# A convolution kept in PSUM and a reordered mixer step, in an adaLN block with an SSM mixer and routed experts

**Trace summary.** The page is one execution under the profiler, slowest core; times in us unless marked ns, Lnnn a source line. Parts: engine busy times, 40 slices in busy tenths (PEclk is TensorE's granted clock), DMA queues, the critical chain, the costliest instruction groups (busy, mean ns, idle before and its releaser), DMA issues. The chain is left out here.

```text
span 6411.1 us, 109995 instructions
## 1 busy us (share of the span) xinstructions
PE 5781.9 (90%) x28797; PEld 4345.1 (68%) x28798; DVE 3957.1 (62%) x10033; ACT 2733.7 (43%) x5780; POOL 3763.9 (59%) x2980
## 2 busy tenths in 40 slices
PE   2888888888888888888859999999999999999899
PEld 0556555565565565565548888888788888888787
DVE  1888888888888888888834444444344444444355
ACT  1555555555555555555513333333333333333322
POOL 0466666666666666666645555555555555555477
PEclk8899999999999999999979999999999999999999
DMA  9243343333343333333348887887877777887687
GB/s 351 107 124 119 106 131 120 111 130 107 117 136 105 119 125 105 122 122 105 129 123 194 196 217 173 213 196 175 228 155 176 186 164 179 211 214 196 106 269 256
DMA packets 338146, 1028.39 MB, mean 160 GB/s; under 512 B 55060, under 2 KB 59412, under 8 KB 337124
## 3 DMA queue, kind: packets, MB, share of 16 engines
q1 hardware_dynamic: 175512, 669.44, 30.3%
q0 software_dynamic: 145568, 321.56, 25.7%
q10 hardware_dynamic: 16816, 34.37, 1.4%
HBM read 580.45 MB, written 444.74 MB: 160 GB/s over the span
## 5 line engine op out<-in xcount | busy, mean ns | idle before, releaser
L1324 POOL DMA_INDIRECT acc_dram<-y_e,ids x576 | 907.9, 1576 | 1115.6 <-ACT y_e L1397 680.3
L1205 PE MATMUL bank<-w_hi,x_hi 128*128 (+1 forms) x2560 | 1058.0, 413 | 0.0
L1205 PE MATMUL bank<-w_hi,x_lo 128*128 (+1 forms) x2560 | 1002.3, 392 | 0.0
L1205 PE MATMUL bank<-w_lo,x_hi 128*128 (+1 forms) x2560 | 1001.5, 391 | 0.0
L938 DVE SCALAR_TENSOR_TENSOR acc<-raw,conv_w,acc 128x128 f32<-128x128 f32 x1920 | 820.3, 498 | 7.3 <-ACT acc L665 7.3
L602 POOL DMA_INDIRECT list_dram<-tok_id,pos x512 | 633.3, 1237 | 155.9 <-issue 154.6
L1415 DVE TENSOR_TENSOR h_lo<-bank,h_hi 128x256 fp32r<-128x256 f32 x576 | 243.5, 423 | 753.5 <-ACT h_hi L1386 746.8
L1397 ACT ACTIVATE y_e<-bank,xg_e 128x512 f32<-128x512 f32 x576 | 396.4, 688 | 693.4 <-PE bank L1205 649.1
L1316 POOL DMA_INDIRECT xg_e<-h_dram,ids x576 | 572.0, 993 | 195.0 <-issue 174.1
L1391 ACT ACTIVATE th_f<-bank 128x256 f32<-128x256 f32 x576 | 221.3, 384 | 1017.6 <-PE bank L1205 964.1
L770 PE MATMUL bank<-xn_t,w_in 128*128 128x128 f32 x5120 | 590.5, 277 | 66.4 <-ACT xn_t L644 66.4
(11 more groups left out here) (248 smaller groups left out, 10997.2 us busy)
## 6 DMA issues: line engine op xcount, KB each, us to landing
hi_dram<-w_hi_m SPq DMA_DIRECT2D x130, 768.0 KB, 7.4
lo_dram<-w_raw SPq DMA_DIRECT2D x130, 768.0 KB, 8.8
w_hi<-hi_dram SPq DMA_DIRECT2D x130, 768.0 KB
w_lo<-lo_dram SPq DMA_DIRECT2D x130, 768.0 KB
w_raw<-in_w_experts_dram SPq DMA_DIRECT2D x128, 768.0 KB
acc_dram<-zeros ACTq DMA_DIRECT2D x2, 16640.0 KB, 102.5
acc_c<-acc_dram SPq DMA_DIRECT2D x128, 256.0 KB, 3.5
h_dram<-h SPq DMA_DIRECT2D x64, 288.0 KB
```

The source lines that it names most:

```text
L1205: last = nc.tensor.matmul(acc, a, b, start=(i == 0), stop=(i == len(terms) - 1))
L1324: pool.indirect_dma_start(acc_dram[r % NACC], bass.IndirectOffsetOnAxis(ap=ids[:, r:r + 1], axis=0), y[:, r % YSLOTS, :], None, compute_op ...
```

**Old kernel.**

| what | value |
|---|---|
| median of 3 runs | 6409.36 us (6405.9 to 6409.71) |
| the profiled execution | 6412.97 us, span 6411.1 us |
| TensorE matmul busy over the span | 5781.9 us (90%) |
| VectorE, GpSimd, ScalarE busy | 3957.1, 3763.9, 2733.7 us |
| mean granted TensorE clock | 0.951 |
| stretch 400 to 3200 us: TensorE, VectorE, ScalarE, GpSimd busy | 2442.33, 2429.49, 1451.91, 1858.00 us |
| stretch 3400 to 6300 us: the same | 2866.66, 1188.05, 1069.31, 1586.24 us |

**Reference program.**

```python
zxbcdt = einsum('bld,ed->ble', xn, in_proj_w)   # z 1024, xBC 1280, dt 16
pad = jnp.pad(xBC, ((0, 0), (DC - 1, 0), (0, 0)))              # DC = 4 taps
conv = sum(pad[:, k:k + l, :] * conv_w[:, k] for k in range(DC)) + conv_b
xBC = conv * sigmoid(conv)                       # xs 1024, B 128, C 128
y = _ssd(xh * dt[..., None], dt * A, Bm, Cm)     # chunks of 128 tokens
y = (y + D * xh) * (z * sigmoid(z))
x1 = x + gate * einsum('bld,ed->ble', y * rsqrt(mean(y * y) + EPS) * gnorm_w, out_proj_w)
```

**Modification.**

`raw` goes away. Input activations `xn_t` are kept three tokens wider (131), with the last three of the chunk before in front, so that each block's matmul gives 131 tokens, and all ten blocks stay in four PSUM half banks (groups of 3, 3, 3 and 1). ScalarE's first tap and VectorE's other three read them there. The masked decay factor `gm` also stays in PSUM, where it is computed in place. On TensorE the transposes of xbc go from the head of the step to the end of the step before, the transposes of xn ahead of the `rows` matmuls, the diagonal part of y ahead of its off-diagonal part, and the off-diagonal part waits for all taps. On VectorE the router's steps go ahead of y, and the state's sum behind two sums of y. On GpSimd the gated residual row `xg` is computed one step later, at the head of the step, `x2s` behind the first normalisation, and the list entries ahead of the root for `r2`. `gz` has two buffers. The core of the diff:

```diff
+        xn_t = sb("xn_t", [P, KD, TAPS - 1 + P])
...
+        def group(g):
+            return range(3 * g, min(3 * g + 3, NE))
+        def raw_of(i):
+            return half((1, 0, 6, 7)[i // 3])[:, i % 3 * (OLD + P):(i % 3 + 1) * (OLD + P)]
...
+                    if f is not None:
+                        at_least(pool, S["x1_done"], f - 1)
+                        pool.wait_ge(S["h_done"], f + 1)
+                        nc.gpsimd.tensor_tensor(xg[:, 1 - p, :], h[:], modrow(G_A, f), ALU.mult).then_inc(S["xg_half"], 1)
+                        pool.wait_ge(S["xg_half"], f + 1)
+                        pool.wait_ge(x_in[1 - p], 16 * (f // 2 + 1))
+                        nc.gpsimd.tensor_tensor(xg[:, 1 - p, :], xg[:, 1 - p, :], xin[:, 1 - p, :], ALU.add).then_inc(S["xg_done"], 1)
...
+                        pool.wait_ge(S["x1s_done"], c + 1)
+                        pool.wait_ge(S["exps"], c + 1)
+                        at_least(pool, S["states_ps"], c)
+                        nc.gpsimd.tensor_tensor(heads(x2s[:]), heads(x1s[:]), per_head(eacs[:, 2 * NH:3 * NH]),
+                                                ALU.mult).then_inc(S["x2s_done"], 1)
...
+                    if f is not None:
+                        act.wait_ge(S["xnT_ps"], f + 1)
+                        act.wait_ge(S["carry"], f + 1)
+                        nc.scalar.copy(xn_t[:, :, OLD:], half(0).rearrange("p (k t) -> p k t", k=KD)).then_inc(S["xnT_sb"], 1)
...
-                        act.wait_ge(S["xbc_ps"], 3 * f + g + 1)
-                        n = (4, 4, 2)[g]
-                        nc.scalar.copy(raw[:, 1 - p, 4 * g:4 * g + n, TAPS - 1:],
-                                       half(1 - g % 2)[:, 0:n * P].rearrange("p (n t) -> p n t", n=n)).then_inc(S["raw_sb"], 1)
...
-                        act.wait_ge(S["raw_sb"], 3 * f + g + 1)
+                        act.wait_ge(S["xbc_ps"], XGROUPS * f + g + 1)
...
-                        for i in range(4 * g, min(4 * g + 4, NE)):
-                            last = nc.scalar.activation(acc[:, i, :], raw[:, 1 - p, i, 0:P], ACT.Identity,
...
+                            last = nc.scalar.activation(acc[:, i, :], raw_of(i)[:, 0:P], ACT.Identity,
                                                         bias=conv_b[:, i:i + 1], scale=conv_w[:, i, 0:1])
                         last.then_inc(S["tap0"], 1)
...
-                        pe.wait_ge(S["xbc_done"], c + 1)
-                        at_least(pe, S["rank_done"], c - 1)
-                        at_least(pe, S["yadd_done"], c)
-                        for i in range(KI):
-                            last = nc.tensor.transpose(bank[1][:, i * P:(i + 1) * P], xbc[:, p, i, :], ident[:])
...
+                    if f is not None:
+                        pe.wait_ge(S["xr_done"], f + 1)
+                        at_least(pe, S["gz_done"], 2 * f - 1)
+                        for k in range(KD):
+                            last = nc.tensor.transpose(half(0)[:, k * P:(k + 1) * P], xr[:, k * P:(k + 1) * P], ident[:])
+                        last.then_inc(S["xnT_ps"], 1)
...
+                        at_least(pe, S["rank_done"], c - 1)
...
-                        at_least(pe, S["gz_done"], 2 * f)
-                        for g in range(3):
-                            if g == 2:
-                                pe.wait_ge(S["raw_sb"], 3 * f + 1)
-                            for i in range((4, 4, 2)[g]):
-                                m = DI + (4 * g + i) * P
-                                for k in range(KD):
-                                    last = nc.tensor.matmul(half(1 - g % 2)[:, i * P:(i + 1) * P], w_in[:, k, m:m + P],
-                                                            xn_t[:, k, :], start=(k == 0), stop=(k == KD - 1))
-                            if g == 2:
-                                for k in range(KD):
-                                    last = nc.tensor.matmul(half(1)[:, 2 * P:2 * P + NH], xn_t[:, k, :],
-                                                            w_in[:, k, DIN - NH:DIN], start=(k == 0), stop=(k == KD - 1))
-                            last.then_inc(S["xbc_ps"], 1)
...
-                        pe.wait_ge(S["l_exp"], 2 * c + 1)
+                        pe.wait_ge(S["btok_sb"], c + 1)
+                        pe.wait_ge(S["small_sb"], c + 1)
+                    if f is not None:
+                        pe.wait_ge(S["xnT_sb"], f + 1)
+                        at_least(pe, S["gz_done"], 2 * f)
+                        for g in range(XGROUPS):
+                            if g == 2 and c is not None:
+                                pe.wait_ge(S["l_exp"], 2 * c + 1)
+                            if g == 3 and t is not None:
+                                transposes()
+                            for i in group(g):
+                                m = DI + i * P
+                                for k in range(KD):
+                                    last = nc.tensor.matmul(raw_of(i), w_in[:, k, m:m + P],
+                                                            xn_t[:, k, :], start=(k == 0), stop=(k == KD - 1))
+                            if g == XGROUPS - 1:
+                                for k in range(KD):
+                                    last = nc.tensor.matmul(half(7)[:, 2 * P:2 * P + NH], xn_t[:, k, OLD:],
+                                                            w_in[:, k, DIN - NH:DIN], start=(k == 0), stop=(k == KD - 1))
+                            last.then_inc(S["xbc_ps"], 1)
+                    if f is None and t is not None:
+                        transposes()
+                    if t is not None:
+                        pe.wait_ge(S["h2T_sb"], t + 1)
+                        if c is not None:
+                            pe.wait_ge(S["m_done"], 2 * c + 2)
+                        for k in range(KD):
+                            last = nc.tensor.matmul(half(4)[:, RT:RT + EXPERTS], h2_t[:, k, :], w_router[:, k, :],
+                                                    start=(k == 0), stop=(k == KD - 1))
+                        last.then_inc(S["rt_ps"], 1)
+                    if c is not None:
+                        pe.wait_ge(S["x1s_done"], c + 1)
+                        pe.wait_ge(S["m_done"], 2 * c + 2)
+                        for hh in range(NH):
+                            last = nc.tensor.matmul(bank[1][:, hh * HD:(hh + 1) * HD], lm[:, hh * P:(hh + 1) * P],
+                                                    x1s[:, hh * HD:(hh + 1) * HD], start=True, stop=True)
+                        last.then_inc(S["ydiag_ps"], 1)
+                    if c is not None:
+                        if f is None:
+                            pe.wait_ge(S["l_exp"], 2 * c + 1)
+                        else:
+                            pe.wait_ge(S["taps"], XGROUPS * (f + 1))
+                            pe.wait_ge(S["dt_raw"], f + 1)
                         at_least(pe, S["state_done"], c)
                         for j in range(2):
                             last = nc.tensor.matmul(bank[3][:, j * 512:(j + 1) * 512], xbc[:, p, 9, :],
                                                     state[:, j * 512:(j + 1) * 512], start=True, stop=True)
                         last.then_inc(S["yoff_ps"], 1)
...
-                            pe.wait_ge(S["raw_sb"], 3 * f + 2 + j)
-                            if j == 1:
-                                pe.wait_ge(S["dt_raw"], f + 1)
+                            pe.wait_ge(S["taps"], XGROUPS * f + 2 - j)
...
-                            pe.wait_ge(S["yadd_done"], c + 1)
-                        nc.tensor.matmul(half(2)[:, 0:EXPERTS], tri_bf[:], picked[:], start=True, stop=True)
-                        nc.tensor.matmul(half(2)[:, EXPERTS:2 * EXPERTS], ones_bf[:], picked[:], start=True, stop=True).then_inc(S["rank_ps"], 1)
+                            pe.wait_ge(S["yoff_sb"], c + 1)
...
+                    if f is not None:
+                        pe.wait_ge(S["xbc_done"], f + 1)
+                        at_least(pe, S["rank_done"], f - 2)
+                        at_least(pe, S["yadd_done"], f)
+                        for i in range(KI):
+                            last = nc.tensor.transpose(bank[1][:, i * P:(i + 1) * P], xbc[:, 1 - p, i, :], ident[:])
+                        last.then_inc(S["xtok_ps"], 1)
...
                 def step(e, f, c, t, q, p, ws):
+                    if f is not None:
+                        at_least(dve, S["z_ps"], 2 * f)
...
-                    if f is not None:
-                        at_least(dve, S["raw_sb"], 3 * f)
-                        ts(raw[:, 1 - p, :, 0:TAPS - 1], raw[:, p, :, P:P + TAPS - 1], col(starts, f), None,
...
                             tt(heads(lm[:, j * DI:(j + 1) * DI], 8, P), heads(lm[:, j * DI:(j + 1) * DI], 8, P),
-                               gm[:].unsqueeze(1).to_broadcast([P, 8, P]), ALU.mult).then_inc(S["m_done"], 1)
```

(137 more changed lines are left out.)

59 lines of the change are left out of this document (9 added, 50 removed).

**Estimate beforehand.** TensorE was to become the bound: 41.5 less 2.3 plus 0.2, given as 39.5 us, and 3 us of waits made 42.5 us a step, 5 less; over 62 steps about 300 us less, 6110 us, range 6030 to 6250.

**Outcome.** New time over old: 0.943, so faster.

The changed kernel takes 6043.52 us (median of four runs; 6040.05 to 6045.38) against 6409.47 us: a ratio of 0.943, 95% interval [0.9413, 0.9446], 366 us less. All of it lies in the mixer: from VectorE's last product of y to the end it is 3195.8 us before and 3194.1 after. That product runs 64 times in each trace, from 216.4 to 3215.3 us before and from 205.1 to 2846.7 us after. A step went from 47.60 to 41.93 us (difference over 63); 63 steps give 357 us, and the first step is reached 11 us earlier.

What follows compares the result with a forecast made beforehand.

Steps and rivals of the forecast that it cites:

- the waits: Mixer step: 3 us a step left for waits that remain or appear, on top of TensorE's busy time.
- who pays: VectorE beside GpSimd: ops with both inputs in SBUF look blocked while GpSimd computes; VectorE then needs 36.6 us a step.
- the router's order: VectorE: router before y brings the picks early, so TensorE's 2.9 us idle until they arrive goes.
- the lm product: VectorE: with a PSUM input it falls from 1.89 to 1.3 us, saving 1.2 us over two uses a step.
- the taps shrink: VectorE: read from PSUM at about 0.3 us each, 30 taps take 9 us instead of 12.7, 3.7 us less.
- TensorE as the bound: Mixer step: TensorE needs 39.5 us and VectorE 36.6 us, so TensorE becomes the bound.
- The new wait for all taps: TensorE, off-diagonal part: its wait for all taps should end about when the diagonal part does.
- the clock: TensorE's output projection: 2.3 us a step slower than the z projection, put down to a lower clock after the idle.

**Why the prediction was right, and where its steps missed.**

**Result.** The forecast was 6110 us within 6030 to 6250; measured were 6043.52 us, near the lower end. Direction and range held, and the gain was 366 us where about 300 were forecast. The forecast added up a step of TensorE: 39.5 us busy (its own terms give 39.4) and 3 us of waits, 42.5 in all. Measured were 39.5 and 2.4, 41.9 in all, so the mis-sized term is the waits. Besides, the first step was reached 11 us earlier, which was not in the sum. The account behind the sum missed in three places (what the taps' fall is owed to, who pays for the blocking, what the router's order is worth), so it is in part luck that the sum came out near.

**Main cause.** VectorE ops with both inputs in SBUF and GpSimd's elementwise ops shut each other out, and the change moved one input of the taps and of the lm products (the masked decay factor gm times lm, 1024 columns each) to PSUM. With the taps' input alone put back in SBUF (read from a weight tile) the changed kernel took 6340.32 us: 297 of the 366 us were lost, and all other parts of the change together gave 69. In that run a GpSimd product of 1.27 us took 6.97, and TensorE waited 2.2 us a step for GpSimd's product x2s and 2.2 for y, against none and 1.7 with the taps in PSUM. With five of GpSimd's long ops cut to 16 columns the same swap cost 52 us (5957.94 against 5906.35), and a tap took 340 ns from SBUF and 335 from PSUM, so the price is the meeting with GpSimd's work and not the second input. The decay factor gm alone put back in SBUF cost 144 us. The two overlap, since 297 and 144 exceed 366; putting both back at once was not tried. Nor were the PSUM inputs in the old order, or the transposes' and GpSimd's new places alone, so how the rest divides stays open.

**Right in size, not in reason: the taps shrink.** The forecast read, from a 16-column subtraction at 0.82 us beside a PSUM-reading product at 0.28 us, that PSUM inputs escape the blocking, and that the taps get shorter by it. The taps went from 12.7 to 7.9 us a step (forecast 9), and the lm product from 1.89 to 1.22 us (forecast 1.3). But with the taps read from SBUF in the new order they took 7.95 us as well, and with gm in SBUF the lm products kept their 1.22. So neither fall needs its PSUM input once the rest of the change is in; what the PSUM inputs give is that GpSimd can run beside these ops. The Trainium skill, "SBUF — State Buffer", section "Who interferes with whom", states that a VectorE instruction with two SBUF inputs contends with a GpSimd one that reads SBUF, and one with at most one SBUF input, outside the two-port modes, does not. The taps agree: 339 ns at the median and 1987 at most before, none over 351 ns after, with the GpSimd product beside them at its 1.27 us.

**Wrong: who pays.** The forecast knew the blocking only as VectorE held up by GpSimd. It goes both ways. With taps from SBUF in the new order no tap was held up (none over 347 ns between 400 and 2800 us), and a GpSimd product of 1.27 us took 6.97; with gm in SBUF a 0.28 us op took 2.1. GpSimd's lateness came back through x2s, the norms and y. GpSimd's own gain (x2s 2883 to 1904 ns) was not in the sum. On VectorE the forecast took off 4.9 us (3.7 + 1.2) and came to 36.6 us a step. The two gave 6.1 (4.8 + 1.3), but other ops grew by about 1.8, among them the router's first two (0.19 to 0.92 and 0.23 to 1.13 us) and the split of the expert weights (w_raw, 1.81 to 2.13, twice), so VectorE's busy time fell by 4.3 us only, from 41.3 to 37.0. That growth was not in the sum either.

**Wrong: the router's order.** The forecast gave the end of the 2.9 us wait for the picks to the router's steps moved ahead of y. Putting that order back cost 38 us: the wait for the picks was then 0.75 us, with 1.5 us for xbc and none for y. In the kernel before, making that move alone cost 212 us: TensorE then waited 6.1 us a step for y instead of 1.7 and 1.0 for y_t, in place of 3.0 for the picks, and ran at a lower mean clock (0.90 against 0.93). The two kernels differ in the length of the taps and in TensorE's order, and no run tells which of them makes the move pay.

**Half right: TensorE as the bound.** Its busy time came out at 39.5 us a step, as forecast. But of the 2.4 us that it waits, 1.7 stand ahead of y's transposes, as before the change. So VectorE's chain from taps through router to y still sets that point. One of the router's first two ops, held up for about as long as a GpSimd op lasts, lies on that chain: with five of GpSimd's long ops cut both took their short times again (0.19 and 0.23 us), the wait nearly vanished, and the kernel took 5906.35 us. The new wait for all taps ahead of the off-diagonal matmuls shows no idle time, as forecast.

**Right: the clock.** The output projection fell from 9.4 to 7.35 us a step; forecast was a gain of 2.3 us, measured 2.0. The windows view of the kernel before, for the first 4.9 us and the next 4.5 us of one such projection, shows it (stretch, its length, busy us of TensorE, its loads, VectorE, ScalarE and GpSimd, then granted clock, DMA share, GB/s):

```profile
1654.60:1659.50 4.90, 4.83 (x8) 2.26 (x9) 4.70 (x20) 2.05 (x7) 2.73 (x3) 0.50 0.17 61
1659.50:1664.00 4.50, 4.50 (x11) 1.87 (x11) 2.06 (x3) 3.14 (x11) 3.71 (x3) 0.99 0.33 131
```

TensorE ran at 1.2 GHz (granted clock 0.50) after idling 1.7 and 2.9 us with 1.1 us of work between, and then at 2.4 GHz (0.99). In the changed kernel only the 1.7 us are left, and the clock over the whole projection was 1.00 in the step read:

```profile
1677.40:1684.40 7.00, 7.00 (x19) 3.17 (x18) 4.12 (x12) 7.00 (x20) 0.80 (x2) 1.00 0.37 149
```

In another step, after 1.92 us of idle, the granted clock was 0.75 over the projection's first 4 us and 1.00 after that, and it took 8.03 us. So the mean is 7.35 and not 7.03.

**What to carry to other kernels.**

Where VectorE and GpSimd are both busy, look for VectorE ops with two SBUF inputs whose longest time is near the length of a GpSimd op, and for GpSimd ops far over their usual time; try giving one of the two inputs a place in PSUM. Then look again, since the contention can move: here part of it went to two small router ops. Price such contention by swapping the operand alone, since the lost time may show on the other engine and come back through a third. A reorder that helps in one kernel may cost in another (38 us gained with all other parts of the change, 212 lost without them, for the router's steps ahead of y), so it has to be judged together with the parts that it will run with.

**What the hardware showed beside that.**

The shut-out need not end with an instruction. With the taps read from SBUF a GpSimd product of 16 columns took 5.9 us, through some twenty back-to-back taps of 0.34 us each, where it took 0.22 us beside taps from PSUM; one of 512 columns took 6.97 us instead of 1.27. In the kernel before, a tap and a GpSimd op took turns. What decides between the two was not tested. The Trainium skill, "SBUF — State Buffer", section "Who interferes with whom", says that whoever issues first has the shared ports for the whole instruction while the other blocks. The single taps of up to 1987 ns beside GpSimd ops of 1.95 us agree; the 5.9 us do not fit one tap's length, and there the measurement decides.

An op need not have two tensor inputs to be held up. The router's first op in the changed kernel, a scaling of one 64-column tile in SBUF, took 0.92 us on the mean where it had taken 0.19, and 0.19 again with five of GpSimd's long ops cut.
